# A transformer block with a mixture of experts: kv kept in PSUM, the logits' matmuls moved within the step, and the start of the tile stage moved under the last scatters

**Trace summary.** One profiled execution on the slowest core, in us unless ns is written; L12 is line 12 of the kernel. 1 busy time (PEld: TensorE's weight loads), 2 busy tenths in 40 slices (PEclk: granted clock), 3 DMA queues, 4 the chain that ended last, 5 costly groups with the idle time before them and its releaser, 6 DMA issues.

```text
span 5082.9 us, 89076 instructions
## 1 busy us (share of the span) xinstructions
PE 4608.2 (91%) x22649; PEld 3806.4 (75%) x22649; DVE 3209.4 (63%) x6155; ACT 1634.6 (32%) x4045; POOL 2901.9 (57%) x2301
## 2 busy tenths in 40 slices
PE   6999899999999982888888888998999999999998
PEld 4877777777778772767767776777788888888886
DVE  6999999999999993444444443454444444444443
ACT  2344444444434440222222322332222222222222
POOL 2577777777777774444444444454455555555554
PEclk8999999999999995999999998999999999999999
DMA  6545455555545453899999999998899999898887
GB/s 227 183 156 184 154 180 162 168 166 173 173 149 186 157 161 126 287 314 295 285 305 317 303 270 297 297 313 263 257 243 250 246 227 262 238 242 216 224 224 190
DMA packets 413885, 1152.42 MB, mean 227 GB/s; under 512 B 57057, under 2 KB 57058, under 8 KB 394930
## 3 DMA queue, kind: packets, MB, share of 16 engines
q0 software_dynamic: 182512, 454.27, 37.4%
q1 hardware_dynamic: 189634, 544.27, 30.5%
q10 hardware_dynamic: 41472, 151.01, 7.9%
HBM read 719.35 MB, written 463.57 MB: 233 GB/s over the span
## 4 chain that ended last, share of the span: by engine, by line
PE 33%; DMA 20%; issue 4%; POOL 2%; DVE 1%; POOLq 1%; SPq 0%; DVEq 0%; ACT 0%; ACTq 0%
DMA out<-c_yo,c_idx 19%; PE ps L1286 10%; PE ps L1288 9%; PE ps L1287 9%; PE ps L1295 3%; PE ps L1314 1%; POOL out L1277 1%; POOL c_xg L1246 1%; DVE c_yo L1530 1%; POOLq L1269 0%; DMA c_wt<-wsp_d 0%; DVE c_xl L1518 0%; DMA wsp_d<-c_stg 0%; DVE c_hTl L1523 0%; POOL c_lists L1258 0%
## 5 line engine op out<-in xcount | busy, mean ns | idle before, releaser
L1277 POOL DMA_INDIRECT out<-c_yo,c_idx x576 | 917.6, 1593 | 1075.5 <-DMA out<-c_yo,c_idx 592.9
L1286 PE MATMUL ps<-c_wt,c_xh 128*128 128x512 f32 x2304 | 966.3, 419 | 40.9 <-issue 22.6
L1288 PE MATMUL ps<-c_wt,c_xl 128*128 128x512 f32 x2304 | 910.4, 395 | 0.0
L1287 PE MATMUL ps<-c_wt,c_xh 128*128 128x512 f32 x2304 | 906.4, 393 | 0.0
L1530 DVE SCALAR_TENSOR_TENSOR c_yo<-ps,c_wc,c_xg 128x512 f32<-128x512 f32 x576 | 432.5, 751 | 707.9 <-DMA out<-c_yo,c_idx 444.6
L1246 POOL DMA_INDIRECT c_xg<-h2g_d,c_idx x576 | 573.2, 995 | 508.9 <-DVE c_yo L1530 396.5
L1514 DVE TENSOR_TENSOR c_hh<-ps,c_sil 128x256 f32<-128x256 f32 x576 | 244.0, 424 | 842.8 <-ACT c_sil L1366 788.7
L431 PE MATMUL ps<-xTh,wTh 128*128 128x512 f32 x1536 | 625.9, 407 | 106.1 <-DVE xTl L800 91.1
L1371 ACT CAST c_xh<-ps 128x512 fp32r<-128x512 f32 x576 | 337.7, 586 | 1101.9 <-PE ps L1295 1037.1
L693 POOL DMA_INDIRECT list_d<-pairs,sidx x512 | 568.2, 1110 | 213.9 <-issue 132.5
L1286 PE MATMUL ps<-c_wt,c_hTh 128*128 128x512 f32 x1152 | 468.7, 407 | 168.6 <-DVE c_hTl L1523 159.6
(11 more groups left out here) (196 smaller groups left out, 8074.7 us busy)
## 6 DMA issues: line engine op xcount, KB each, us to landing
c_wt<-wsp_d SPq DMA_DIRECT2D x69, 2048.0 KB
c_wt<-wsp_d SPq DMA_DIRECT2D x69, 1024.0 KB
sraw<-wex SPq DMA_DIRECT2D x194, 256.0 KB
wsp_d<-shigh SPq DMA_DIRECT2D x192, 256.0 KB
wsp_d<-sraw SPq DMA_DIRECT2D x192, 256.0 KB
c_stg<-wex ACTq DMA_DIRECT2D x96, 512.0 KB
wsp_d<-c_sgh ACTq DMA_DIRECT2D x96, 512.0 KB
wsp_d<-c_stg ACTq DMA_DIRECT2D x96, 512.0 KB
```

Of the source, the lines that this page charges most:

```text
L1277: nc.gpsimd.indirect_dma_start(out=out, out_offset=bass.IndirectOffsetOnAxis(ap=idx[:, n:n + 1], axis=0), in_=yo[:, n % 4, :], in_offset=N ...
L1286: nc.tensor.matmul(o, lh, rh, start=first, stop=False)
L1287: nc.tensor.matmul(o, lh, rl, start=False, stop=False)
L1288: return nc.tensor.matmul(o, ll, rh, start=False, stop=last)
```

**Starting point.**

| what | value |
|---|---|
| time, median of 3 runs | 5099.27 us (5093.23 to 5112.04) |
| the profiled execution's own time | 5084.64 us |
| its span in the profile | 5082.9 us |
| TensorE, VectorE, ScalarE, GpSimd busy, whole span | 91%, 63%, 32%, 57% |
| 1000 to 1504 us (token stage): TensorE, VectorE, GpSimd busy | 464.56, 490.81, 384.54 us |
| the same stretch: granted TensorE clock, DMA share | 0.97, 0.52 |
| 1950 to 2110 us (between the stages): TensorE, VectorE busy | 84.62, 58.03 us |
| 4000 to 5000 us (tile stage): TensorE busy, granted clock | 996.62 us, 1.00 |

**Reference program.**

```python
h = _layernorm(x) * (1 + ca) + sa
xn = _layernorm(h, ln_gamma, ln_beta)
k, v, r = xn @ Wk.T, xn @ Wv.T, xn @ Wr.T
kv = k * v
csum = jnp.cumsum(kv * td ** t_idx, axis=1)            # along the 2048 tokens
wkv = tf * kv + td * shifted(csum)
x = x + ga * ((sigmoid(r) * wkv) @ Wo.T)
h = _layernorm(x) * (1 + cb) + sb
# twice, with own weights (32 experts of 512 -> 256 -> 512, top 2):
scores = softmax(h @ router_w); weights, experts = lax.top_k(scores, 2)
y = sum over the two experts of weight * ((silu(h @ wg) * (h @ wu)) @ wd)
x = x + gb * (out0 + out1) / 2
```

**Patch.** Three things change. In the token stage kv is written over v in PSUM, and the decayed product over k in PSUM; k with its bias goes to the buffer that later receives wkv; the running sum has a row for each chunk, so that the copy of its total falls away. The logits' matmuls come after the transposes of the next step's rows, and the groups are renumbered. Between the stages, the last 16 scatters are issued by the tile stage, the search of the lists runs beside them, the order of the experts is read out before the lists arrive, and the numbering for the waits comes later.

```diff
-PROJ = ((0, 1, 2), (8, 9, 10), (11, 12, 13), (18, 20, 21))
-OUTP, RANK, BACKT, LOGIT, FRONTT = 3, 7, 14, 19, 22
+PROJ = ((0, 1, 2), (8, 9, 10), (11, 12, 13), (18, 19, 20))
+OUTP, RANK, BACKT, FRONTT, LOGIT = 3, 7, 14, 21, 25
...
-                who, m, v = (k_biased, kv_ready, r_sig)[PROJ[dc].index(q0)], 4, dc + 1
+                who, m, v = (scan, wkv_ready, r_sig)[PROJ[dc].index(q0)], 4, dc + 1
...
-                project(b, s, 3, (0,))
+                project(b, s, 3)
+                front(b, s)
                 if not (first and s == 0):
                     logits(b, s)
-                project(b, s, 3, (1, 2))
-                front(b, s)
...
+            ranks(B, 0)
             output(B, 0)
-            ranks(B, 0)
...
-                wait(act, kv_ready, cnt(b, s, 4, dc))
-                nc.scalar.activation(kb[:], bank(s, PROJ[dc][0]), ACT.Identity,
+                wait(act, s_ready, cnt(b, s, 4, dc - 1))
+                nc.scalar.activation(aa[:, dc % 2, :], bank(s, PROJ[dc][0]), ACT.Identity,
...
+            scatter(B, -3, 11, 16)
+            scatter(B, -2, 0, 6)
             rstd(b_var, vab, h2_ready, rsb, b_rstd, B, -1)
-            scatter(B, -3, 11, 16)
-            scatter(B, -2, 0, 16)
-            scatter(B, -1, 0, 16)
+            scatter(B, -2, 6, 16)
...
             def chunk(b, s, dc):
-                u = dc % 2
+                kb, kv, wk = aa[:, dc % 2, :], bank(s, PROJ[dc][1]), bank(s, PROJ[dc][0])
...
-                V.scalar_tensor_tensor(out=kv[:], in0=bank(s, PROJ[dc][1]), scalar=bias[:, 1, dc:dc + 1],
-                                       in1=kb[:], op0=ALU.add, op1=ALU.mult).then_inc(kv_ready, 1)
+                V.scalar_tensor_tensor(out=kv, in0=kv, scalar=bias[:, 1, dc:dc + 1],
+                                       in1=kb, op0=ALU.add, op1=ALU.mult).then_inc(kv_ready, 1)
...
-                    V.tensor_copy(cs[:, 0:1], total[:, dc:dc + 1]).then_inc(carry, 1)
+                    V.tensor_copy(cs[:, dc, 0:1], cs[:, dc, TT:TT + 1]).then_inc(carry, 1)
...
-                V.scalar_tensor_tensor(out=wk[:], in0=kv[:], scalar=gs[:, dc, s:s + 1],
+                V.scalar_tensor_tensor(out=wk, in0=kv, scalar=gs[:, dc, s:s + 1],
                                        in1=pw[:, dc, :], op0=ALU.mult, op1=ALU.mult).then_inc(wk_ready, 1)
...
-                V.tensor_copy(total[:, dc:dc + 1], cs[:, TT:TT + 1]).then_inc(totaled, 1)
-                wait(dve, s_ready, cnt(b, s, 4, dc - 1))
-                V.scalar_tensor_tensor(out=aa[:, u, :], in0=kv[:], scalar=tfc[:, dc:dc + 1],
-                                       in1=cs[:, 0:TT], op0=ALU.mult, op1=ALU.add).then_inc(wkv_ready, 1)
+                V.scalar_tensor_tensor(out=aa[:, dc % 2, :], in0=kv, scalar=tfc[:, dc:dc + 1],
+                                       in1=cs[:, dc, 0:TT], op0=ALU.mult, op1=ALU.add).then_inc(wkv_ready, 1)
...
             topk(B, -2)
+            place(B, -2)
             residual(B, -1)
-            place(B, -2)
             modulate(B, -1)
...
-            nc.gpsimd.iota(slot[:], [[P, COLS]], base=0, channel_multiplier=1).then_inc(numbered, 1)
-            nc.gpsimd.iota(before[:], [[16, COLS * P // 2], [0, 2]], base=0, channel_multiplier=0,
-                           allow_small_or_imprecise_dtypes=True).then_inc(numbered, 1)
-            nc.gpsimd.iota(odd[:], [[0, COLS * P // 2], [P, 2]], base=0, channel_multiplier=0,
-                           allow_small_or_imprecise_dtypes=True).then_inc(numbered, 1)
+            for i in range(sidx.shape[2]):
+                nc.gpsimd.indirect_dma_start(
+                    out=list_d, out_offset=bass.IndirectOffsetOnAxis(ap=sidx[:, 1, i:i + 1], axis=0),
+                    in_=pairs[:, 1, i, :], in_offset=None).then_inc(placed, 16)
...
+            pool.wait_ge(placed, 16 * sidx.shape[2])
...
+            pe.wait_ge(listed, 1)
+            for c in range(COLS):
+                last = nc.tensor.transpose(ps[0:1, 4 + c // 4, c % 4 * P:(c % 4 + 1) * P], eidx[:, c:c + 1], ident[:])
+            last.then_inc(t_done, 1)
             pe.wait_ge(l_in, 16 * COLS)
...
             pe.wait_ge(t_exp, 1)
-            pe.wait_ge(t_must, 1)
```

More of the change, by code:

```diff
@@ L145, in build @@
         first_entry = whole.enter_context(nc.sbuf_tensor("first_entry", [P, GE], F32))
+        slot = whole.enter_context(nc.sbuf_tensor("slot", [P, COLS], U32))
+        sidx = whole.enter_context(nc.sbuf_tensor("sidx", [P, 2, TJ * G * 2], U32))
+        pairs = whole.enter_context(nc.sbuf_tensor("pairs", [P, 2, TJ * G * 2, 2], F32))
         with nc.cleanup_on_exit():
@@ L155, in stage_a @@
     ps, ident, base, first_entry = L["ps"], L["ident"], L["base"], L["first_entry"]
+    sidx, pairs = L["sidx"], L["pairs"]
     xf, mod_d, h2g_d, list_d, wsp_d = L["xf"], L["mod_d"], L["h2g_d"], L["list_d"], L["wsp_d"]
@@ L177, in stage_a @@
         gs = sb("gs", [P, KC, 4])
-        cs = sb("cs", [P, TT + 1])
-        total = sb("total", [P, KC])
-        kb = sb("kb", [P, TT])
+        cs = sb("cs", [P, KC, TT + 1])
         sg = sb("sg", [P, 2, TT])
-        kv = sb("kv", [P, TT])
-        wk = sb("wk", [P, TT])
         aa = sb("aa", [P, 2, TT])
@@ L189, in stage_a @@
         shigh = sb("shigh", [P, 2, C], F32R)
-        sidx = sb("sidx", [P, 2, R * 2], U32)
-        pairs = sb("pairs", [P, 2, R * 2, 2])
         rws = sb("rws", [P, KC, GE])
@@ L255, in stage_a @@
         g_nm = sem("g_nm")
-        totaled = sem("totaled")
         x_split = sem("x_split")
@@ L274, in worked @@
             if n < 0:
-                return n == -1 and q >= FRONTT
+                return n == -1 and FRONTT <= q < FRONTT + KC
             behind = 2 if q == RANK else 1 if OUTP <= q < RANK or BACKT <= q < BACKT + KC or q == LOGIT else 0
@@ L627, in step @@
                 stage_hi(b, at + 5)
-                if back_too:
-                    logits(b, s)
                 stage_hi(b, at + 6)
@@ L634, in step @@
                 hi(b, s, 3)
+                if back_too:
+                    logits(b, s)
             normed(0, -1)
@@ L736, in _ @@
                     step(b, s, False)
+            scatter(B, -3, 11, 16)
+            scatter(B, -2, 0, 6)
             rstd(b_var, vab, h2_ready, rsb, b_rstd, B, -1)
-            scatter(B, -3, 11, 16)
-            scatter(B, -2, 0, 16)
-            scatter(B, -1, 0, 16)
+            scatter(B, -2, 6, 16)
             pool.wait_ge(scattered[0], 2 * B * 16 * 16)
-            pool.wait_ge(scattered[1], 2 * B * 16 * 16)
+            pool.wait_ge(scattered[1], (2 * B - 1) * 16 * 16)
         @block.vector
@@ L803, in chunk @@
             def chunk(b, s, dc):
-                u = dc % 2
+                kb, kv, wk = aa[:, dc % 2, :], bank(s, PROJ[dc][1]), bank(s, PROJ[dc][0])
                 dve.wait_ge(k_biased, cnt(b, s, 4, dc + 1))
                 dve.wait_ge(proj_done, cnt(b, s, 12, 3 * dc + 2))
-                wait(dve, wkv_ready, cnt(b, s, 4, dc))
-                V.scalar_tensor_tensor(out=kv[:], in0=bank(s, PROJ[dc][1]), scalar=bias[:, 1, dc:dc + 1],
-                                       in1=kb[:], op0=ALU.add, op1=ALU.mult).then_inc(kv_ready, 1)
-                wait(dve, wkv_ready, cnt(b, s, 4, dc))
-                wait(dve, totaled, cnt(b, s, 4, dc))
+                V.scalar_tensor_tensor(out=kv, in0=kv, scalar=bias[:, 1, dc:dc + 1],
+                                       in1=kb, op0=ALU.add, op1=ALU.mult).then_inc(kv_ready, 1)
+                wait(dve, wkv_ready, cnt(b, s - 1, 4, dc + 1))
                 if s == 0:
-                    V.memset(cs[:, 0:1], 0.0).then_inc(carry, 1)
+                    V.memset(cs[:, dc, 0:1], 0.0).then_inc(carry, 1)
                 else:
-                    V.tensor_copy(cs[:, 0:1], total[:, dc:dc + 1]).then_inc(carry, 1)
+                    V.tensor_copy(cs[:, dc, 0:1], cs[:, dc, TT:TT + 1]).then_inc(carry, 1)
                 dve.wait_ge(kv_ready, cnt(b, s, 4, dc + 1))
-                wait(dve, scan, cnt(b, s, 4, dc))
-                V.scalar_tensor_tensor(out=wk[:], in0=kv[:], scalar=gs[:, dc, s:s + 1],
+                V.scalar_tensor_tensor(out=wk, in0=kv, scalar=gs[:, dc, s:s + 1],
                                        in1=pw[:, dc, :], op0=ALU.mult, op1=ALU.mult).then_inc(wk_ready, 1)
@@ L821, in chunk @@
                 dve.wait_ge(carry, cnt(b, s, 4, dc + 1))
-                V.tensor_tensor_scan(cs[:, 1:TT + 1], ones[:, 0:1].to_broadcast([P, TT]), wk[:],
-                                     cs[:, 0:1], ALU.mult, ALU.add).then_inc(scan, 1)
+                V.tensor_tensor_scan(cs[:, dc, 1:TT + 1], ones[:, 0:1].to_broadcast([P, TT]), wk,
+                                     cs[:, dc, 0:1], ALU.mult, ALU.add).then_inc(scan, 1)
                 dve.wait_ge(scan, cnt(b, s, 4, dc + 1))
-                V.tensor_copy(total[:, dc:dc + 1], cs[:, TT:TT + 1]).then_inc(totaled, 1)
-                wait(dve, s_ready, cnt(b, s, 4, dc - 1))
```

(57 more changed lines are left out.)

**Forecast.** VectorE was taken to bound the token stage, with TensorE the limit after the change. From 5099 us, 105 us for 32 steps and 40 us for the start of the tile stage gave 4954 us, range 4905 to 5010 us.

**Effect.** Change in run time: -2.3%.

The change made the kernel faster: 4982.9 us median (4980.56 to 4988.96) against 5098.25 us for the kernel before beside it, a ratio of 0.9771 with a 95% interval of 0.975 to 0.9793, so about 117 us (106 to 127). The profiled execution's span fell from 5082.9 to 4979.4 us, by 103.5 us.

What follows compares the result with a forecast made beforehand.

Steps and rivals of the forecast that it cites:

- VectorE's products would fall to some 745 ns: Token stage, four chunks a step: two products from 1459 and 1091 to 745 ns, 154 ns copy gone; 4.9 us of VectorE.
- TensorE would then be the limit, at a gain of 3.3 us a step: Token stage: VectorE becomes shorter than TensorE's own 51.6 us of a 56 us step; 32 x 3.3 = 105 us gained.
- The step's length: Token stage: one step of 512 tokens was taken to last 504/9 = 56 us.
- the moved logits would fill the stretch in which TensorE waited for the split rows: Token stage, end of a step: the moved logits' matmuls fill TensorE's wait, 31.4 us in 504 us.
- banks held longer would cost about 1 us a step: Token stage: h2's transposes wait for a scan and a product instead of one product, about 1 us a step.
- the start would bring 25 us to the first tile and 15 us behind it: Between the stages: first matmul about 25 us sooner, places about 3 us earlier; 15 us more from weights no longer late.
- it would keep its rate: Tile stage: it keeps its rate, so the gains of token stage and start, 105 and 40 us, reach the end.
- The way to a slower kernel: Token stage: PSUM products and scans no shorter, longer-held banks stall TensorE 3 us a step, giving 5155 us; slower had 0.04.

**Why the prediction was right, and where a term was off.**

The forecast was 4954 us, 145 us faster: 105 us from the steps of the token stage, 40 us from the start of the tile stage. Measured were 4982.9 us, about 117 us faster.

**The main cause.** VectorE bounded the token stage (busy 490.81 of 504 us), and kv in PSUM shortened its work: with kv in PSUM alone the kernel took 0.9886 of the time before, 58 us less; with the logits' matmuls moved alone 1.0009, nothing; with the new start alone 0.9931, 35 us less; with kv in PSUM and the moved logits together 0.985, 76 us less. Half of the gain is thus kv in PSUM by itself, a third the start, and the rest, some 20 us, the moved logits, which pay only once VectorE is shorter. The products of VectorE that take kv became shorter because GpSimd no longer holds them up, as the next paragraph shows.

**That VectorE's products would fall to some 745 ns: right, and larger than counted.** The product that forms wkv fell from 1459 to 751 ns, the decayed product from 1091 to 759 ns, the scan from 1410 to 1280 ns, and the copy of the total is gone. Over eight whole steps the chunks lost 5.7 us of VectorE a step; 4.9 us had been forecast. The prediction had only compared rows and named no reason; the cause is now shown. GpSimd's operations on 512 columns (some 1.3 us each) hold up a VectorE product whose operands both lie in SBUF: wkv products that met one took 1864 ns in the kernel before and 751 ns with kv in PSUM, and those that met none 743 and 751 ns. With six of GpSimd's sixteen such operations a step cut to 16 columns, the wkv product of the kernel before fell from 1459 to 953 ns with its operands where they were, and that kernel took 0.9782 of its time.

**That TensorE would then be the limit, at a gain of 3.3 us a step: the term that was mis-sized.** The steps gained 2.1 us each, 57.22 to 55.11 us, so 68 us where 105 had been forecast. The prediction took VectorE's loss in the chunks for a loss of VectorE as a whole. But GpSimd's operations did not go away; they now fall on other VectorE operations with all operands in SBUF. In the same eight steps the second product of the first normalisation went from 1325 to 1559 ns and a four-column operation behind the statistics (`vaf`) from 1620 to 2266 ns, so that VectorE lost only 3.5 us a step net. With 52.4 us it is no shorter than TensorE by any margin (52.8 us), and each waits for the other: TensorE still 1.9 us a step (4.1 us before), where 4.4 us had been forecast to shrink to about 1. With the same part of GpSimd's work left out of the kernel after, the second product fell to 1069 ns, VectorE got out of the way, TensorE was busy 498.78 of 504 us, and the step came to 52.69 us: that is the limit which the prediction took for reached. The step's length itself was also misread, as 56 us from counts of instructions in a stretch that was not cut at whole steps; it was 57.2 us, and TensorE's own work 53 us and not 51.6 us.

**That the moved logits would fill the stretch in which TensorE waited for the split rows: in the main wrong.** With the logits moved alone that wait stayed, 31.1 us in 504 us where it was 31.4 us. With kv in PSUM alone it was already down to 11.5 us, and the moved logits brought it to 8.7 us. What they removed besides is a wait of VectorE, 7.4 us for v's projection of the last chunk, which had stood behind the logits.

**That banks held longer would cost about 1 us a step: right in place, too large in size.** TensorE's wait ahead of the transposes of h2 is now mostly for the scan, 7.8 us in 504 us, 0.9 us a step. But most of it replaces the wait for h2 that was there before: the whole wait grew from 8.1 to 11.3 us, about 0.3 us a step.

**That the start would bring 25 us to the first tile and 15 us behind it: nearly right in the sum, in part by luck.** The end of the token stage, counted at 3 us, became 9.5 us shorter (8.2 us with the new start alone), and the way from the last indices to the first tile, for which the other 22 us were meant, only 13.5 us. The list search runs beside the last scatters, and the weights are asked for 12.5 us after the last indices instead of 57.6 us; but TensorE waits for the lists in both kernels, and counted from those indices its work on them begins only 6.4 us sooner (43.6 us, 50.1 before). The tile stage became 12.1 us shorter. That it would keep its rate did not quite hold: after a twentieth of its 4608 `ps<-c_wt,c_xh` matmuls it was 19.7 us ahead (155.2 against 174.9 us), of which 7.6 us were lost again by its end. Why they were lost was not tested.

**The way to a slower kernel**, products in PSUM no shorter and banks stalling TensorE 3 us a step, did not occur: the products fell to 751 and 759 ns.

**What to carry to other kernels.**

When one operand of a VectorE product can stay in PSUM, look at what GpSimd does beside it: the saving is the time that GpSimd had cost the product (1459 to 751 ns here), and part of it comes back at the next VectorE operation that has all its operands in SBUF. Before filling an engine's idle time with other work, ask which engine ends that idle time; as long as that one is full, moving work gains nothing. Read a step's length between two marks of the same instruction, not from counts in a stretch cut anywhere.

**What the hardware showed that was not expected.**

A tiny operation can be held up as long as a large one. The kernel before forms `vaf`, four columns, once a step; it took between 171 and 6953 ns, 1207 ns in the median, with a single tensor operand. Two of the 34 took 171 and 172 ns; each of the 32 others ended within 0.06 us behind the end of a GpSimd operation on 512 columns. With six of GpSimd's sixteen such operations a step cut to 16 columns, the median was 708 ns. In the list search of the kernel before a 64-column operation with one tensor operand took 3.50 us beside an iota of 3.59 us on GpSimd, and 0.20 us in the kernel after, which has no iota there, while a 64-column difference of two SBUF operands beside that same iota took 0.23 us. The Trainium skill, page "SBUF — State Buffer", section "Who interferes with whom", has both: operations of the first kind (`tensor_scalar`) can enter the modes with two ports and then contend with GpSimd, while two SBUF inputs contend only with a GpSimd operation that reads SBUF. The trace agrees, with 3.50 against 0.23 us, and the iota's row lists no input; but the difference began 0.05 us ahead of that iota, so the pair is a weak test.

One VectorE product of the normalisation that began 0.28 us ahead of a GpSimd operation took 4.62 us in the kernel after, from 1237.57 us until three GpSimd operations of 1.3 us in a row had ended: it was held up by more than one operation, though its record begins ahead of all three.
